# Attention on 64-row heads, with three score banks, values by half columns, and outputs stored untransposed

### What is the reference?

```python
x = x + gla_attention(layernorm(x), ...)
y = layernorm(x)
# H = 256, num_heads = 16, D = 16, B = 8, S = 1024
q, k, v = (rmsnorm(y, ln1_w) @ w.T for w in (wq, wk, wv))   # per head: (B, 16, S, 16)
scores = einsum('bhqd,bhkd->bhqk', q, k) * D ** -0.5
probs = softmax(scores, axis=-1)
out = einsum('bhqk,bhkd->bqhd', probs, v).reshape(B, S, H)
h = y + out @ wo.T
x = x + h + moe(rmsnorm(h, ln2_w), gate_w, w1, w2, w3)
```

### Which lines change?

- Each pair has one key tile; a score or a maxima matmul takes the 64 rows of its head alone. The maxima units alternate between the heads, starting with the second.
- Three score banks instead of two. Each key tile has two half steps: a score, a whole maxima unit (two matmuls) on the other head's rows, a score, and the value matmuls for 256 of the 512 columns of each group.
- The maxima are split into a high and a low part by GpSimd before their transpose, which goes through a score bank, and ScalarE negates both parts at once.
- The output is not transposed or divided in the attention stage. ScalarE copies it and it is stored as it is. The projection stage loads the sums, inverts them on VectorE, stores the inverses, loads them broadcast, multiplies the output by them, and feeds the result to the projection without transposes.

```diff
-    kst = [[sb(f"kst{r}_{h}", [P, N], f32r) for h in range(2)] for r in range(RING)]
+    kst = [sb(f"kst{r}", [P, N], f32r) for r in range(RING)]
...
-    p_e = [... for r in range(2)]
+    p_e = [... for r in range(EB)]
...
+    def slot(e):
+        return e if e <= NEG_AT else e + 1
+    def column(j):
+        return 1 - j % 2, j // 2
+    def rows(h):
+        return slice(R * h, R * h + R)
...
+        def evacuate(n, half):
+            act.wait_ge(s["pv_done"], n * KT + 2)
+            act.wait_ge(s["o_free"], n + 1)
+            nc.scalar.copy(oT[half][:], p_o[:]).then_inc(s["oT_done"], 1)
...
-                nc.scalar.activation(probs[...], p_e[e % 2][:], ACT.Exp, scale=SCALE).then_inc(s["e_done"], 1)
+                nc.scalar.activation(probs[...], p_e[(slot(e) if more1 else e) % EB][:], ACT.Exp, scale=SCALE).then_inc(s["e_done"], 1)
+                if e == 3:
+                    evacuate(pair, r % 2)
                 if e == NEG_AT and more1:
-                    negated(pair + 1, (r + 1) % 2)
+                    negated(pair + 1, (r + 1) % 2, (NEG_AT + 1) % EB)
...
+        def split(pair, half):
+            pool.wait_ge(s["m_red"], pair * 16 + 18)
...
+            g.tensor_copy(hl[:, :, 0], mxq[half][:]).then_inc(s["hi_done"], 1)
+            pool.wait_ge(s["hi_done"], pair + 1)
+            g.tensor_tensor(hl[:, :, 1], mxq[half][:], hl[:, :, 0].bitcast(f32), ALU.subtract).then_inc(s["hl_done"], 1)
...
         def body(pair, i, r, more1, more, more3):
-            for j in range(16):
-                if j == 0:
-                    evacuate(pair)
-                if j == 4 and more1:
-                    low_part(pair + 1, (r + 1) % 2)
-                if j == 8:
-                    normalise(pair, (r + 1) % 2)
-                if more:
+            if more:
+                for j in range(16):
                     reduce(pair + 2, r % 2, j)
...
-            mm(p_m[j % 2][...], qst[r][:, qt * P:(qt + 1) * P], kst[r][h][:, kh * 512:(kh + 1) * 512], ...)
+            mm(p_m[j % 2][...], qst[r][rows(h), qt * P:(qt + 1) * P], kst[r][rows(h), kh * 512:(kh + 1) * 512], ...)
...
-        def values(pair, r, kt):
-            pe.wait_ge(s["e_done"], pair * 32 + (4 * kt + 6))
+        def values(r, kt, part, read):
+            if part == 0:
+                pe.wait_ge(s["e_done"], read)
+            at = 256 * part
             for h in range(2):
                 for a in range(2):
-                    last = mm(p_o[32 * (2 * h + a):32 * (2 * h + a) + 32, :], vst[...][:, kt % KT, h, :],
-                              probs[(2 * kt + h) % 4][:, a * 512:(a + 1) * 512], ...)
-            last.then_inc(s["pv_done"], 1)
+                    last = mm(p_o[32 * (2 * h + a):32 * (2 * h + a) + 32, at:at + 256], vst[...][:, kt % KT, h, :],
+                              probs[(2 * kt + h) % 4][:, a * 512 + at:a * 512 + at + 256], ...)
+            if part == 1:
+                last.then_inc(s["pv_done"], 1)
...
             for kt in range(KT):
-                scores(kt, 0)
-                if kt > 0 and more:
-                    max_half(pair + 2, r2, 4 * kt - 1)
-                scores(kt, 1)
...
+                for half in range(2):
+                    scores(kt, 2 * half)
+                    if more:
+                        max_half(pair + 2, r2, 4 * kt + 2 * half)
+                        max_half(pair + 2, r2, 4 * kt + 2 * half + 1)
+                    if 4 * kt + 2 * half == NEG_AT and more1:
+                        pe.wait_ge(s["e_done"], pair * SLOTS + (NEG_AT + 2))
+                        max_transpose(pair + 1, (NEG_AT + 1) % EB)
+                    scores(kt, 2 * half + 1)
+                    if kt == 1 and half == 0:
                         pe.wait_ge(s["oT_done"], pair + 1)
-                    values(pair, r, kt - 1)
-                scores(kt, 2)
-                scores(kt, 3)
...
-                if kt == OT_AT:
-                    output_transpose(pair)
+                    values(r, kt - 1, half, pair * SLOTS + ((slot(4 * kt - 1) if more1 else 4 * kt - 1) + 4))
...
+            for k in range(2):
+                sp.dma_start(rd[half][:, k], rd_d[b, half, 8 * k:8 * k + 8].rearrange("g (o q) -> g o q", o=1).to_broadcast([8, 16, HT])).then_inc(s[f"rd{half}"], 16)
...
+            V_.tensor_tensor(oT[half][:], oin[half][:], rd[half][:], ALU.mult).then_inc(s["oT_done"], 1)
```

### Where does the old version spend its time?

How to read it: one execution, slowest core, us unless ns; L and a number is a source line. 1 busy time by engine, 2 the same in 40 slices (tenths; PEclk the granted TensorE clock), 3 DMA queues, 4 the chain that set the end, 5 groups by cost and what they waited for, 6 DMA issues and landing times. The chain is left out here.

```text
span 3614.8 us, 64942 instructions
## 1 busy us (share of the span) xinstructions
PE 3226.5 (89%) x19056; PEld 2116.2 (59%) x19057; DVE 2386.9 (66%) x4072; ACT 1894.9 (52%) x3374; POOL 584.8 (16%) x846
## 2 busy tenths in 40 slices
PE   5888888849999999999999999997956999999980
PEld 4766666634545455454554545544845888888870
DVE  5666666648888878878878878862567444444436
ACT  3555555513676666666666666664523333333320
POOL 1222222210000000000000000000123444444430
PEclk7899989968999999999999999998878999999995
DMA  1333333321111111111111111114932111111119
GB/s 33 105 104 104 104 104 104 109 99 52 41 54 45 49 51 43 54 41 53 46 48 53 41 54 43 51 31 141 289 105 81 47 51 51 49 49 51 49 46 367
DMA packets 195841, 279.74 MB, mean 77 GB/s; under 512 B 26792, under 2 KB 129472, under 8 KB 195792
## 3 DMA queue, kind: packets, MB, share of 16 engines
q1 hardware_dynamic: 154320, 209.90, 17.9%
q0 software_dynamic: 16128, 44.06, 3.9%
q10 hardware_dynamic: 25344, 25.17, 2.2%
HBM read 158.37 MB, written 118.49 MB: 77 GB/s over the span
## 5 line engine op out<-in xcount | busy, mean ns | idle before, releaser
L779 DVE TENSOR_REDUCE b_mxq<-b_p_m 128x1 f32<-128x1024 f32 x1024 | 1205.5, 1219 | 312.7 <-PE b_p_m L833 304.6
L737 ACT ACTIVATE b_probs<-b_p_e 128x512 f32<-128x512 f32 x2048 | 1112.0, 595 | 509.6 <-PE b_p_e L887 504.8
L887 PE MATMUL b_p_e<-b_qst,b_kst 128*128 128x512 f32 x2048 | 799.7, 436 | 5.9 <-ACT b_probs L737 5.9
L887 PEld LDWEIGHTS b_p_e<-b_qst,b_kst 128*128 128x128 f32 x2048 | 343.5, 187 | 599.6 <-ACT b_probs L737 577.2
L833 PE MATMUL b_p_m<-b_kst,b_qst 128*128 128x512 f32 x2048 | 645.3, 402 | 29.9 <-DMA b_vst<-v_d 24.5
L862 PE MATMUL b_p_o<-b_probs,b_vst 128*32 128x512 f32 x4104 | 546.5, 605 | 0.9 <-ACT b_probs L737 0.9
L833 PEld LDWEIGHTS b_p_m<-b_kst,b_qst 128*128 128x128 f32 x2048 | 388.0, 191 | 116.6 <-issue 24.9
L1443 ACT ACTIVATE d_act<-d_p_up 128x512 f32<-128x512 f32 x136 | 81.3, 597 | 487.3 <-PE d_p_up L1505 487.3
L753 POOL DMA_DIRECT2D o_d<-b_o_s x64 | 34.8, 544 | 1637.9 <-DVE b_o_s L805 1637.9
L1520 PE MATMUL d_p_y<-w2T,d_hT 128*128 x1096 | 258.7, 379 | 0.8 <-ACT d_hT L1437 0.8
L1505 PE MATMUL d_p_up<-up_hi,d_xh 128*128 x544 | 250.7, 461 | 1.5 <-DVE d_xl L1462 1.5
(11 more groups left out here) (259 smaller groups left out, 4160.5 us busy)
## 6 DMA issues: line engine op xcount, KB each, us to landing
b_qst<-qk_d SPq DMA_DIRECT2D x384, 64.0 KB
b_kst<-qk_d SPq DMA_DIRECT2D x384, 64.0 KB
x1y_d<-a_x1y SPq DMA_DIRECT2D x32, 512.0 KB, 3.9
qk_d<-a_hi SPq DMA_DIRECT2D x32, 512.0 KB, 2.8
qk_d<-a_lo SPq DMA_DIRECT2D x32, 512.0 KB, 3.7
v_d<-a_v_s SPq DMA_DIRECT2D x16, 1024.0 KB, 6.9
b_vst<-v_d SPq DMA_DIRECT2D x64, 256.0 KB
c_xy<-x1y_d SPq DMA_DIRECT2D x16, 1024.0 KB
```

Of the source, the lines that this page charges most:

```text
L737: nc.scalar.activation(probs[e // 2 % 4][:, (e % 2) * 512:(e % 2 + 1) * 512], p_e[e % 2][:], ACT.Exp, scale=SCALE).then_inc(s["e_done"], 1)
L779: V_.reduce_max(mxq[half][:, j:j + 1], p_m[j % 2][:], AX.X).then_inc(s["m_red"], 1)
L887: mm(p_e[a][:], kst[r][h][:, kt * P:(kt + 1) * P], qst[r][:, a * 512:(a + 1) * 512], start=True, stop=True).then_inc(s["e_ps"], 1)
```

### How long did it take before?

| quantity | before |
|---|---|
| median of three runs | 3614.97 us |
| the profiled execution's own time | 3616.42 us |
| its span in the profile | 3614.8 us |
| TensorE matmul, busy | 3226.5 us (89%) |
| VectorE, busy | 2386.9 us (66%) |
| ScalarE, busy | 1894.9 us (52%) |
| mean granted TensorE clock | 0.932 of full speed |

### What did the forecast say?

TensorE set the pace before; VectorE was to bound attention afterwards, at 19.8 us per pair instead of 25.2. Sum: 3615 - 335 (attention) + 10 (projection) - 5 (clearing) = 3285 us, range 3220 to 3400.

### Did it help?

New time over old: 0.9543, so faster.

The changed kernel takes 3448.78 us (median of four runs, 3445.94 to 3453.36) against 3614.55 us in the runs beside it: a ratio of 0.9543, 95% interval 0.9526 to 0.9559, 165.8 us faster. The prediction was 3285 us with 3220 to 3400: the side was right, and the gain was half of what was forecast.

What follows compares the result with a forecast made beforehand.

Steps and rivals of the forecast that it cites:

- the side: Whole kernel: faster, the same or slower than before; chances 0.93 for faster, 0.02 for the same, 0.05 for slower.
- The main cause of the gain: Attention, TensorE: scores on 64 rows and maxima on the other 64 run at once, about 0.5 us per half step.
- half of the values 0.5 us, about 1.0 to 1.1 us: Attention half step on TensorE: score beside maximum about 0.5 us plus half the values 0.5 us, below VectorE's 1.18 us.
- the new bound is VectorE, 16 x 1.18: Attention, per head pair: VectorE's maxima take 18.9 us, plus about 0.9 us for stalls and output copy: 19.8 us.
- 335 us predicted: Attention stage gain: 19.8 us for 25.2 us, 5.4 us in each of 62 pairs.
- about 10 us more: Projection stage: loses transposes, moves 0.5 MB more per half batch, starts with a store and reload of inverses.
- the slower side: Attention: row groups do not overlap, 25 us per pair stays, added value matmuls cost 2 us: 3730 us, chance 0.05.
- the clearing of fewer tiles: Key tiles: half of their clearing goes, 5 us less.

### Why the side was right and the size was wrong

**The main cause of the gain was predicted, and it is shown.** The change lets a score matmul on 64 rows of the array run beside a maxima matmul on the other 64. With the padded 128-row key tiles alone put back, the half step (half of a key tile: two scores, two maxima matmuls and half of the values) grew from 1.23 to 1.69 us and the kernel took 3840.5 us instead of 3448.8: the overlap is worth 391.7 us, and without it the rest of the change costs 226 us against 3614.6 us before. The Trainium skill, "TensorE: Matmul & The Clock Gate", Part 3 (Packing small matmuls), says that matmuls on different row groups start about 4 ns apart; here the two starts agree to 10 ns. The evidence used for it was a group of 32-row matmuls in the first stage whose busy time, 20.0 us, was far below count times length, 512 times 294 ns. The conclusion was right, but this comparison alone does not carry it, because matmuls that use all 128 rows are pipelined too and show the same sign, though a weaker one:

```profile
L589 PE MATMUL a_p_g<-a_V,a_AT 128*128 128x64 f32 x512 | 74.2, 290 | 0.0
```

What does carry it are the starts in the same trace: the four 32-row matmuls of a set start within 50 ns, at 140.29, 140.33, 140.34 and 140.34 us, and the next set 0.11 us later, while 128-row matmuls of the same width (128 columns) start 0.11 us apart one by one.

**Failed: "half of the values 0.5 us, about 1.0 to 1.1 us" per half step.** It measured 1.23. The value matmuls of a key tile were timed to the next scores, 0.99 us, and halved, as if all of it were streaming. Halved they take 0.57 us, so by estimate 0.99 - 0.57 = 0.42 us is the stream of 256 columns and 0.15 us comes once per visit. The scores at a turn between scores and values hold 0.34 and 0.32 us instead of the 0.23 of a run. A half step thus has 2 x 0.23 + 0.42 = 0.88 us of streaming and 0.35 us of turning, and the change makes sixteen visits per pair instead of eight. The same sum with four scores in line gives 4 x 0.23 + 0.42 + 0.35 = 1.69 us, what the kernel with padded tiles measured. The same page of the Trainium skill says that a weight load overlaps a running matmul only when their row groups differ. The trace does not agree: in the kernel before, where every matmul of this stage uses all rows, a weight load of 0.19 us starts 0.03 us after a running matmul and ends 0.04 us before the next one starts at 1500.26 us:

```profile
1500.00 0.42 PE L887 MATMUL b_p_e<-b_qst,b_kst 128*128 128x512 f32 x1
1500.03 0.19 PEld L833 LDWEIGHTS b_p_m<-b_kst,b_qst 128*128 128x128 f32 x1
```

So that rule does not explain why a turn costs more than a run, and the cause of the 0.35 us stays open.

**Failed with it: "the new bound is VectorE, 16 x 1.18".** TensorE kept the pace, at 16 x 1.23 = 19.7 us. VectorE's own limit is lower than the mean of one maximum says: with its input ready it did ten in 11.40 us, 1.13 us from start to start. With 0.33 us for the output copy and 0.65 us for the transpose of the maxima, an undisturbed pair is 20.66 us, against 19.8 predicted: about 53 us over 62 pairs.

**Missing from the sum: the loop.** Twice as many value instructions made TensorE's loop of four pairs so long that it is held each time it starts again: fourteen times 3.0 to 3.5 us lie between two of its starts where 0.57 are usual, and in nine cases the granted clock then falls to 0.50 for a few microseconds. By the distances of the output copies, 62 pairs took 53.7 us more than 62 undisturbed ones. The kernel before has no hold. In each hold a packet of the instruction queue starts; from 950 us to the end of the stage that queue moved 128 packets, and in the kernel before none. Two kernels that do the values once per key tile differ only in the form of these matmuls: one instruction of 512 columns instead of two of 256 made the hold vanish, cut the instruction queue's packets from 156 to 26 and brought 62.9 us. With the maxima on the rows of the scores, the same instructions at half the clock, the queue moved 156 packets too, but there was no hold, at 48.8 us a pair. So the length of the loop alone does not make the hold; TensorE must also be fast. That the hold is the program being fetched again is read from these packets; at what length it begins was not tried.

With these two the attention stage adds up: 335 us predicted, less 53 for the longer pair and 54 for the holds, plus about 10 for the last two pairs, which have no maxima and which the sum left out, and 4 since a pair took 25.26 us before and not 25.2, is about 242 us; the gain was 241.5.

**Failed: "about 10 us more" for the projection stage.** Between its first and last half batch it lost 68.5 us, 201.3 against 132.8 us. Only transfers were priced there, and the order on VectorE was not read: the new multiplication stands behind the choice of experts, which waits for the router, which stands behind the projection, which waits for the multiplication. With it moved ahead of the choice the kernel took 3418.2 us and the stage 163.6 us instead of 201.3; with the broadcast loads of inverses left out as well 3381.8 us and 134.3 us, the length before the change. Order and the loads of inverses share the loss, about 38 and 29 us.

**Did not happen: the slower side,** no overlap and an extra cost of dispatch, 3730 us. Its mechanism was well chosen: without the overlap the changed kernel does end slower, by 6.2%. Its price was too low by 110 us: TensorE then needs 27.2 us per pair, where 25 us and 2 us for the added value matmuls were priced, and the projection stage loses its 68 us besides.

The balance: 93.5 us in attention, 58.5 us in the projection stage, and about 12 us elsewhere make the 164 us between 3285 and 3448.8. Of the 12 us, 4 are the clearing of fewer tiles (5 us forecast; the first output copy came 0.9 us earlier), 5 lie between the last output copy and the first sum of the projection stage (31.9 us against 26.9), and the rest is no more than executions differ by.

### What carries over to other kernels?

Small contractions on disjoint row groups ran side by side on TensorE here, but each turn between scores and column-tiled values cost time of its own, 0.35 us for the way there and back: price a half visit by its stream plus the whole turn, and not by halving a measured visit. Splitting a long visit can pay all the same, when the engines behind it have only two or three buffers: with both halves of the values in one visit, the same instructions took 111 us more. When a division or a copy is moved to another stage, follow the ring of waits there in each engine's own order, and look at the instruction queue's packets when a loop grows.

### What was not expected of the hardware?

With scores and maxima on the same 64 rows, TensorE was busy for 250.00 of 250.00 us and yet the granted clock stayed at 0.50 (1.2 GHz) through the whole of attention (850 to 3950 us); one 64-row matmul ran at a time, with a visit of values every 3 us. With 128-row matmuls in the same order the clock was 1.00 from 870 to 900 us and 0.99 from 1500 to 1750 us, and with two 64-row matmuls side by side 1.00 and 0.99 there. In all three kernels the clock had been 0.50 while only maxima were made, from 806 to 850 us. The Trainium skill, "TensorE: Matmul & The Clock Gate", Part 1, gives 2.4 GHz for the busy state; by the profile's busy time that run disagrees, and the measurement decides. What it is that kept the clock down was not tried further; the half step was 3.01 us there, against 1.69 with 128 rows.
